# All value projections of the cross attention ahead of its key projections, with the loads and calls ordered for it

## The edit

The table of jobs is reordered: jobs 0 to 3 are the values of sequence 0 and jobs 4 to 7 the values of sequence 1, on banks 4 to 7 both times; jobs 8 to 11 are the keys of sequence 0 on the same banks, jobs 12 to 15 the keys of sequence 1. Waits that name a job by number follow. The first loads change places: sequence 0 before 1, the first value piece ahead of the context and of the keys, the rows early. The lists of calls of all five engines are reordered through the whole kernel, with no call added or removed. On VectorE the first value copy now precedes the splits, on ScalarE the sigmoid precedes them, and on GpSimd the attention masks no longer come first.

```diff
     JOBS = [(0, 0, 0, 4, None), (0, 0, 1, 5, None), (0, 0, 2, 6, None), (0, 0, 3, 7, None),
-            (1, 0, 0, 4, 0), (1, 0, 1, 5, 1), (1, 0, 2, 6, 2), (1, 0, 3, 7, 3),
-            (0, 1, 0, 0, None), (1, 1, 0, 1, None), (0, 1, 1, 5, 5), (1, 1, 1, 0, 8),
-            (0, 1, 2, 1, 9), (1, 1, 2, 5, 10), (0, 1, 3, 0, 11), (1, 1, 3, 1, 12)]
+            (0, 1, 0, 4, 0), (0, 1, 1, 5, 1), (0, 1, 2, 6, 2), (0, 1, 3, 7, 3),
+            (1, 0, 0, 4, 4), (1, 0, 1, 5, 5), (1, 0, 2, 6, 6), (1, 0, 3, 7, 7),
+            (1, 1, 0, 0, None), (1, 1, 1, 1, None), (1, 1, 2, 5, 9), (1, 1, 3, 0, 12)]
...
-        elif i >= 8:
-            pe.wait_ge(c.s_xlo[i - 8], 1)
+        elif is_key:
+            pe.wait_ge(c.s_xlo[at], 1)
...
# SyncE: the loads
-        rec.load(sp, 1)
         rec.load(sp, 0)
+        rec.load(sp, 1)
+        c.load_columns(sp)
+        c.load_piece(sp, WV)
+        c.load_rows(sp)
         c.load_piece(sp, CTX)
-        c.load_columns(sp)
+        c.load_piece(sp, WV + 1)
         c.load_piece(sp, WK)
-        c.load_piece(sp, WK + 1)
-        c.load_piece(sp, WV)
-        c.load_piece(sp, WK + 2)
-        c.load_piece(sp, WV + 1)
         c.load_piece(sp, WV + 2)
         c.load_piece(sp, WV + 3)
...
# GpSimd
-        gqa.pool_masks(pool)
         ret.pool_zero(pool)
         c.pool_identity(pool)
         c.norm_pow(pool, 0, 0)
         c.norm_pow(pool, 1, 0)
         rec.pool_gate_weights(pool)
...
# TensorE, behind rec.pe_transpose, rec.pe_gates and jobs 0 to 4
+        cross.pe_job(pe, 5)
         rec.pe_hT(pe, 0)
         rec.pe_hT(pe, 1)
-        cross.pe_job(pe, 5)
         cross.pe_job(pe, 6)
+        cross.pe_job(pe, 7)
         c.norm_transpose(pe, 0, 1, 0)
-        cross.pe_job(pe, 7)
-        cross.pe_queries(pe, 0)
         cross.pe_job(pe, 8)
-        c.norm_transpose(pe, 1, 1, 1)
-        cross.pe_queries(pe, 1)
-        cross.pe_scores(pe, 0)
         cross.pe_job(pe, 9)
         cross.pe_job(pe, 10)
+        cross.pe_queries(pe, 0)
         cross.pe_job(pe, 11)
+        cross.pe_job(pe, 12)
+        c.norm_transpose(pe, 1, 1, 1)
+        cross.pe_scores(pe, 0)
+        cross.pe_queries(pe, 1)
...
# ScalarE
         rec.act_xT(act)
+        rec.act_sigmoid(act)
         c.hi(act, CTX)
         c.hi(act, WK)
-        c.hi(act, WK + 1)
-        rec.act_sigmoid(act)
-        c.hi(act, WK + 2)
         rec.act_decay(act)
         rec.act_root(act)
+        c.hi(act, WK + 1)
+        c.hi(act, WK + 2)
...
# VectorE
+        rec.dve_stats(dve, 0)
         rec.dve_stats(dve, 1)
-        rec.dve_stats(dve, 0)
         c.norm_apply(dve, 0, 0)
         c.norm_apply(dve, 1, 0)
+        cross.dve_value(dve, 0)
+        rec.dve_coef(dve)
         c.lo(dve, CTX)
         c.lo(dve, WK)
-        rec.dve_coef(dve)
-        c.lo(dve, WK + 1)
-        c.lo(dve, WK + 2)
         rec.dve_gated(dve)
         rec.dve_neg(dve)
-        cross.dve_value(dve, 0)
         cross.dve_value(dve, 1)
...
# VectorE, feed-forward of sequence 1
         ffn.dve_argument(dve, 1, 0)
+        ffn.dve_argument(dve, 1, 1)
         gqa.dve_x(dve, 0)
         ffn.dve_activation(dve, 1, 0)
-        ffn.dve_argument(dve, 1, 1)
+        ffn.dve_activation(dve, 1, 1)
         gqa.dve_key(dve, 4)
+        ffn.dve_add(dve, 1)
+        gqa.dve_rotate(dve, 0)
         gqa.dve_sums(dve, 0)
-        gqa.dve_rotate(dve, 0)
-        ffn.dve_activation(dve, 1, 1)
+        c.norm_stats(dve, 1, 3, 1.0 + F32_EPS, F32_EPS * EPS)
+        c.norm_apply(dve, 1, 3)
         gqa.dve_rotate(dve, 1)
-        ffn.dve_add(dve, 1)
```

More of the change, by code:

```diff
@@ L1747, in _ @@
-        c.load_tables(sp)
-        c.load_piece(sp, GK_CTX)
+        c.load_piece(sp, FFN_IN + 2)
+        c.load_tables(sp)
+        c.load_piece(sp, FFN_IN + 1)
+        c.load_piece(sp, GK_CTX)
+        c.load_piece(sp, FFN_IN + 3)
+        c.load_piece(sp, WO[1])
+        ret.load_weights(sp)
         c.load_piece(sp, FFN_IN + 4)
-        c.load_piece(sp, WO[0])
+        c.load_piece(sp, WO[3])
         c.load_piece(sp, FFN_IN + 5)
+        c.load_piece(sp, GV_CTX)
+        c.load_piece(sp, WO[2])
@@ L1752, in _ @@
+        c.load_piece(sp, GK)
+        c.load_piece(sp, GV)
+        c.load_piece(sp, GQ[3])
         c.load_piece(sp, GQ[2])
[L1753 to L1754 removed]
         c.load_piece(sp, GQ[0])
[L1756 to L1758 removed]
+        c.load_piece(sp, GQ[1])
+        ret.load_projection(sp, 2)
+        c.load_piece(sp, MOE + 1)
         c.load_piece(sp, MOE)
[L1760 to L1761 removed]
@@ L1886, in _ @@
         cross.pe_scores(pe, 2)
-        cross.pe_job(pe, 13)
-        cross.pe_job(pe, 14)
-        cross.pe_job(pe, 15)
+        cross.pe_transpose(pe, 1)
+        cross.pe_project(pe, 0)
+        cross.pe_mix(pe, 1)
+        cross.pe_queries(pe, 4)
         cross.pe_scores(pe, 3)
[L1891 to L1896, removed]
         ret.pe_total(pe, cross)
         gqa.pe_job(pe, 0, cross, ffn)
+        cross.pe_transpose(pe, 2)
+        cross.pe_project(pe, 1)
         cross.pe_mix(pe, 2)
-        cross.pe_project(pe, 1)
+        cross.pe_scores(pe, 4)
+        cross.pe_transpose(pe, 3)
         cross.pe_queries(pe, 5)
-        cross.pe_transpose(pe, 3)
         cross.pe_project(pe, 2)
@@ L1905, in _ @@
         cross.pe_scores(pe, 5)
+        cross.pe_queries(pe, 6)
         cross.pe_project(pe, 3)
+        gqa.pe_keys(pe, 0)
+        cross.pe_queries(pe, 7)
         cross.pe_transpose(pe, 4)
-        cross.pe_queries(pe, 6)
+        ffn.pe_x(pe, 0, cross)
+        cross.pe_scores(pe, 6)
+        ffn.pe_side(pe, 0, 0, 0, cross, ret)
         cross.pe_mix(pe, 4)
[L1910 to L1914, removed]
         ffn.pe_side(pe, 0, 1, 0, cross, ret)
         cross.pe_transpose(pe, 5)
+        ffn.pe_side(pe, 0, 0, 1, cross, ret)
+        gqa.pe_job(pe, 1, cross, ffn)
         ffn.pe_side(pe, 0, 1, 1, cross, ret)
[L1918 to L1921, removed]
+        cross.pe_project(pe, 4)
         ffn.pe_out(pe, 0, 0)
         ffn.pe_out(pe, 0, 1)
-        cross.pe_project(pe, 4)
+        cross.pe_mix(pe, 5)
+        gqa.pe_job(pe, 2, cross, ffn)
         cross.pe_scores(pe, 7)
@@ L2071, in _ @@
         c.hi(act, WQ[1])
+        cross.act_job(act, 8)
+        ret.act_decay(act)
+        cross.act_job(act, 9)
+        cross.act_queries(act, 0)
+        cross.act_job(act, 10)
+        cross.act_job(act, 11)
+        c.norm_hi(act, 1, 1, 1)
         c.hi(act, WQ[2])
-        cross.act_job(act, 4)
-        cross.act_queries(act, 0)
-        cross.act_job(act, 5)
         c.hi(act, WQ[3])
-        c.norm_hi(act, 1, 1, 1)
         cross.act_queries(act, 1)
-        cross.act_job(act, 8)
         cross.act_exp(act, 0)
-        cross.act_job(act, 6)
@@ L2082, in _ @@
-        cross.act_job(act, 7)
-        cross.act_job(act, 9)
-        cross.act_job(act, 11)
-        cross.act_job(act, 10)
+        cross.act_job(act, 12)
+        cross.act_job(act, 13)
+        c.hi(act, GK_CTX)
+        cross.act_queries(act, 2)
         cross.act_probs(act, 0)
-        cross.act_queries(act, 2)
-        c.hi(act, GK_CTX)
         cross.act_exp(act, 1)
-        cross.act_job(act, 12)
+        cross.act_job(act, 14)
+        cross.act_queries(act, 3)
+        cross.act_probs(act, 1)
@@ L2106, in _ @@
+        c.hi(act, GV_CTX)
+        gqa.act_key_squares(act, 0)
         cross.act_probs(act, 3)
         cross.act_queries(act, 5)
-        gqa.act_key_squares(act, 0)
-        gqa.act_weight(act, 0, cross)
+        cross.act_exp(act, 4)
+        c.hi(act, GK)
+        cross.act_queries(act, 6)
         cross.act_exp(act, 5)
+        c.hi(act, GV)
+        gqa.act_keys(act, 0, cross)
+        ffn.act_round_x(act, 0)
         cross.act_probs(act, 4)
-        cross.act_queries(act, 6)
-        ffn.act_round_x(act, 0)
@@ L2144, in _ @@
         ffn.act_square(act, 1, 0)
-        gqa.act_value(act, 3, cross)
-        ffn.act_linear(act, 1, 0)
-        gqa.act_x(act, 0)
-        ffn.act_tanh(act, 1, 0)
         ffn.act_gate(act, 1, 1)
         ffn.act_square(act, 1, 1)
+        gqa.act_value(act, 3, cross)
+        ffn.act_tanh(act, 1, 0)
+        gqa.act_x(act, 0)
+        ffn.act_linear(act, 1, 0)
+        ffn.act_linear(act, 1, 1)
+        ffn.act_tanh(act, 1, 1)
+        moe.act_weight(act, 1, cross)
         gqa.act_key_squares(act, 4)
         gqa.act_squares(act, 0, cross)
-        ffn.act_linear(act, 1, 1)
-        ffn.act_tanh(act, 1, 1)
+        ffn.act_round_out(act, 1)
+        gqa.act_value(act, 5, cross)
+        moe.act_weight(act, 2, cross)
+        moe.act_weight(act, 3, cross)
         gqa.act_squares(act, 1, cross)
+        moe.act_weight(act, 4, cross)
         gqa.act_keys(act, 4, cross)
-        gqa.act_value(act, 5, cross)
-        ffn.act_round_out(act, 1)
-        moe.act_weight(act, 2, cross)
+        ret.act_x(act, 1)
+        moe.act_weight(act, 5, cross)
         gqa.act_queries(act, 0)
+        ret.act_v(act, 1)
         gqa.act_squares(act, 2, cross)
-        ret.act_x(act, 1)
-        ret.act_v(act, 1)
+        ret.act_qk(act, 1)
```

(65 more changed lines are left out.)

372 lines of the change are left out of this document (175 added, 197 removed).

## The computation

```python
x = x + recurrence(layernorm(x))                # gates, exp, scan over 128 rows
x = x + cross_attention(layernorm(x), ctx)      # 16 heads of 128
x = x + ffn_fp8(layernorm(x))                   # gelu(x wg) * (x wl), then w_linear
x = x + retention(layernorm(x))                 # ternary weights
x = x + grouped_query_attention(layernorm(x), ctx)   # 16 heads, 4 kv heads
x = x + experts(layernorm(x))                   # 16 experts, 4 a row, and a shared one

def cross_attention(xq, ctx):                   # per sequence
    q = (xq @ Wq).reshape(128, 16, 128) / sqrt(128)
    k = (ctx @ Wk).reshape(128, 16, 128)
    v = (ctx @ Wv).reshape(128, 16, 128)
    p = softmax(einsum('bqhd,bkhd->bhqk', q, k))
    return einsum('bhqk,bkhd->bqhd', p, v).reshape(128, 2048) @ Wo
```

## The kernel as it stood

| what | before |
|---|---|
| median of 3 runs | 241.88 us |
| the profiled execution | 242.31 us |
| its span, slowest core (all: 236.3 to 240.6) | 240.6 us |
| TensorE matmuls busy | 212.7 us (88%) |
| TensorE weight loads busy | 166.3 us (69%) |
| VectorE busy | 192.2 us (80%) |
| ScalarE busy | 143.3 us (60%) |
| GpSimd busy | 90.9 us (38%) |
| read from HBM | 26.42 MB |
| chain that ended last: TensorE, VectorE, issue, DMA | 51%, 22%, 11%, 7% |

### Profiler output for the unedited kernel

The page is one execution under the profiler, slowest core; times in us unless marked ns, Lnnn a source line. Parts: engine busy times, 40 slices in busy tenths (PEclk is TensorE's granted clock), DMA queues, the critical chain, the costliest instruction groups (busy, mean ns, idle before and its releaser), DMA issues.

```text
span 240.6 us, 5353 instructions; the slowest of 8 cores (236.3 to 240.6 us)
## 1 busy us (share of the span) xinstructions
PE 212.7 (88%) x1960; PEld 166.3 (69%) x1960; DVE 192.2 (80%) x409; ACT 143.3 (60%) x346; POOL 90.9 (38%) x109
## 2 busy tenths in 40 slices
PE   0698999998999999975789999999999999979990
PEld 0546877886988788742467776567779896669980
DVE  2568897878889969689789899998989975675893
ACT  2996576886969792375436739588567671313220
POOL 6400401095151055115465375963535331301420
PEclk9999999999999999999799999999999999988998
DMA  6999979887170020039500004060650000000000
GB/s 129 324 334 341 289 231 329 308 240 246 67 240 3 0 93 0 4 132 280 176 3 0 3 0 135 1 196 0 156 174 3 0 4 0 3 1 3 22 3 22
DMA packets 8665, 27.02 MB, mean 112 GB/s; under 512 B 1088, under 2 KB 1856, under 8 KB 8512
## 3 DMA queue, kind: packets, MB, share of 16 engines
q1 hardware_dynamic: 8640, 26.68, 36.0%
HBM read 26.42 MB, written 0.26 MB: 111 GB/s over the span
## 4 chain that ended last, share of the span: by engine, by line
PE 51%; DVE 22%; issue 11%; DMA 7%; POOL 5%; ACT 3%; DVEq 0%; SPq 0%; POOLq 0%; ACTq 0%
DMA staging_ring<-in_piece 7%; PE ps L76 7%; PE ps L78 7%; PE ps L77 7%; PE ps L660 5%; PE ps L1464 5%; PE ps L1480 4%; PE ps L1007 3%; DVE x_residual L1697 3%; PE ps L642 2%; POOL small L286 2%; DVE oss_weights_then_experts L268 2%; PE ps L1446 2%; DVE x_normed L290 2%; PE ps L966 2%
## 5 line engine op out<-in xcount | busy, mean ns | idle before, releaser
L76 PE MATMUL ps<-xT_parts,oss_weights_then_experts 128*128 128x128 f16 x184 | 33.3, 224 | 0.1
L77 PE MATMUL ps<-xT_parts,oss_weights_then_experts 128*128 128x128 f16 x184 | 33.3, 225 | 0.0
L78 PE MATMUL ps<-xT_parts,oss_weights_then_experts 128*128 128x128 f16 x184 | 33.3, 224 | 0.0
L286 POOL TENSOR_TENSOR small<-small,neghalf 128x1 f32<-128x1 f32 x12 | 9.1, 765 | 46.8 <-DVE small L281 46.8
L268 DVE SCALAR_TENSOR_TENSOR oss_weights_then_experts<-staging_ring,oss_weights_then_experts 128x768 f16<-128x768 f32 (+1 forms) x23 | 24.3, 1074 | 2.1 <-ACT oss_weights_then_experts L257 2.1
L1431 POOL TENSOR_TENSOR oss_keys_values_then_gqa<-oss_keys_values_then_gqa,keys_and_tables 128x1024 f32<-128x1024 f32 x8 | 15.1, 1893 | 26.4 <-DVE keys_and_tables L1426 26.4
L1417 ACT ACTIVATE oss_keys_values_then_gqa<-ps,keys_and_tables 128x256 f32<-128x256 f32 x32 | 17.8, 569 | 5.1 <-DVE keys_and_tables L1406 4.1
L257 ACT ACTIVATE oss_weights_then_experts<-staging_ring 128x768 f16<-128x768 f32 (+1 forms) x23 | 20.1, 914 | 0.9 <-DMA staging_ring<-in_piece 0.8
L1697 DVE SCALAR_TENSOR_TENSOR x_residual<-ps,retention_then_experts,x_residual 128x256 f32<-128x256 f32 x34 | 16.4, 482 | 5.2 <-PE ps L78 3.8
L613 POOL TENSOR_TENSOR work<-work,small 128x512 f32<-128x512 f32 x8 | 8.7, 1091 | 28.3 <-DVE small L608 28.2
L1662 POOL TENSOR_TENSOR retention_then_experts<-gqa_weights,retention_then_experts 128x512 f16<-128x512 f32 (+1 forms) x10 | 10.1, 1011 | 24.5 <-ACT retention_then_experts L1656 24.5
(11 more groups left out here) (258 smaller groups left out, 677.4 us busy)
## 6 DMA issues: line engine op xcount, KB each, us to landing
staging_ring<-in_piece SPq DMA_DIRECT2D x22, 512.0 KB, 8.3
staging_ring<-in_piece SPq DMA_DIRECT2D x17, 384.0 KB, 4.5
gqa_weights<-in_piece SPq DMA_DIRECT2D x8, 512.0 KB, 8.7
oss_weights_then_experts<-in_piece SPq DMA_DIRECT2D x4, 512.0 KB, 10.0
gqa_weights<-in_ret_weights SPq DMA_DIRECT2D x1, 1024.0 KB, 14.3
x_residual<-in_x SPq DMA_DIRECT2D x2, 128.0 KB, 2.8
ctxT_raw<-in_piece SPq DMA_DIRECT2D x1, 256.0 KB, 3.9
out<-x_residual SPq DMA_DIRECT2D x2, 128.0 KB, 1.7
```

The source lines that it names most:

```text
L76: nc.tensor.matmul(out, a[0], b[0], start=start, stop=False, skip_group_check=True)
L77: nc.tensor.matmul(out, a[0], b[1], start=False, stop=False, skip_group_check=True)
L78: return nc.tensor.matmul(out, a[1], b[0], start=False, stop=stop, skip_group_check=True)
```

## On the chip

Run time went up by 7.3%.

The changed kernel takes 259.07 us (median, 258.38 to 259.29), the kernel before beside it 241.55, 241.88, 257.98 and 258.56 us. The ratio is 1.073, 95% interval 1.0698 to 1.0763: 7.3% slower. Executions of the kernel before in which some cores show a lowered granted TensorE clock (those of 258 us) are left out of the ratio, while of the changed kernel there was no execution without such cores.

What follows compares the result with a forecast made beforehand. TensorE was taken to bound the kernel for most of its length; 0.6 + 1.3 - 0.8 + 1.0 + 0.3 = 2.4 us off 241.9 gave 239.5 us, between 234.5 and 243.5 us.

Steps and rivals of the forecast that it cites:

- The step that failed: Whole kernel: same products on the same tiles, so the change can only move TensorE's idle time; 2.4 us gained in sum.
- The slower outcome that the prediction did describe: Attention chain, started 4 us later with little cover, opens gaps that later stages inherit: 244 us; no separate chance given.
- The first chain: Start: first normalized rows and gate weights reach TensorE about 0.6 us sooner, with sequence 0 loaded first and masks moved back.
- Value jobs without a gap: Behind the gates: eight value jobs keep TensorE fed for 14.8 us, to about 27 us, needing nothing from the splits.
- The waits before 60 us: TensorE's wait of 0.85 us at 22 us and part of the others before 60 us vanish, about 1.3 us together.
- the delays forecast at 2 to 4 us: Behind the value jobs: the recurrence's transposes and the first queries come some 2 to 4 us later.
- The price of this: Before 60 us: later transposes and queries, and fewer value jobs as filler in the softmax chain, give back 0.8 us.
- The 1.0 us forecast between 100 and 120 us: Sequence 1's feed-forward, called earlier on VectorE and TensorE, wins back about 1.0 of 5.6 us idle.
- The tail: After 200 us: nearly the same chain of additions, with 8.8 us of TensorE idle time; a gain of 0.3 us.

## Review

### Why the prediction was wrong

**The main cause.** The clock of TensorE fell. In the profiled execution of the changed kernel it was granted 0.81 of full speed from about 16 to 178 us on four cores. Over eleven executions 54 of 88 cores were lowered (mean granted clock under 0.95), some in every execution; in the kernel before 22 of 304 cores were. In the profiled execution the cores that kept their clock end at 235.4 to 239.6 us and the others at 255.5 to 256.7 us. The fall hangs on what the cross attention's float32 value products are fed with: with zeros for their operands, and the same instructions at the same places, none of 80 cores was lowered and the kernel took 242.14 us, against 28 of 48 cores and 258.98 us with real operands on the same chip.

**The step that failed.** The prediction said that the change, which computes the same products on the same tiles, can only move TensorE's idle time, and summed idle time. That put the price of a change in the clock at nothing, while an order of work can change how often the clock falls. The kernel before was profiled at a mean clock of 0.98 to 1.00 on its cores, but one of its three times was 258.56 us beside 241.55 and 241.88 us. This 7% had to be read as a second price that the kernel sometimes pays, and the question whether the change makes it pay more often deserved a chance of its own. Nothing measured by then said which order would. The slower outcome that the prediction did describe, an attention chain that opens gaps and ends at 244 us, is not what happened: the cores that kept their clock ended at 235.4 to 239.6 us.

**Why more often becomes always.** The cores were lowered in pairs (0 and 1, 2 and 3, and so on), and the slowest core is the time. In the kernel before 11 of 152 pairs were lowered. If pairs fall independently, at least one of four does in 1 - (141/152)^4 = 26% of executions; seen were 8 of 38. In the changed kernel 27 of 44 pairs were lowered, which by the same sum leaves (17/44)^4 = 2% of executions untouched. Both are estimates from these counts.

**What of the change does it.** Not the earlier start: with that undone 34 of 48 cores were still lowered. Not the eight value jobs in a row alone: with their table in the kernel before 6 of 32, and in the changed kernel with the loads and the calls of ScalarE and VectorE beside them as before 8 of 40. Not those surroundings alone: with them beside four value jobs 2 of 32. With zeros in the second four value jobs 14 of 48 cores were lowered, and with zeros in the first four 12 of 96, so that leaving out either half of the row lowers the count. What was shown is that real operands in the value products are necessary, that the changed kernel's share needs both halves, and that neither the row of eight nor the new surroundings reach it alone. That the operands act through the current that the products draw was not measured. Why the two together do so is open: the fall comes at 15.5 to 21 us, on many cores before the fifth value job has begun, and no stretch of busy time looked at tells the cores that fell from those that did not (in one execution a core that fell and one that held had TensorE, VectorE and ScalarE all busy for 4.00, 3.93 and 3.92 us between 14 and 18 us). The counts of single runs are small (32 to 96 cores), and the chip of the runs with half the zeros, with the table alone and with the surroundings lowered the kernel before more readily (18 of 152 cores) than the chip of the runs on the start and with zeros in all (4 of 152). The changed kernel was counted only on the latter (28 of 48) and in its first measurement (26 of 40, on a chip that is not recorded), and not beside those runs.

**What the clock costs.** From 15.8 to 178.5 us are 162.7 us, and at 0.81 they would cost a TensorE that never waits 162.7 x 0.19 = 31 us, an estimate. Between the medians of the two groups of cores, 236.5 and 256.1 us, lie 19.6 us. TensorE was busy for 234.9 us on core 4 and for 209.8 us on core 0, 25 us more, and idle for 21.8 and 26.3 us: 4.5 us were paid out of waits.

**The terms of the sum, at full clock.** The first chain was forecast 0.6 us shorter, by loading sequence 0 first and moving the masks back; TensorE's first transposes start at 4.93 us in place of 6.83 us on core 0, 1.9 us earlier, and the gate products at 7.50 us in place of 9.07 us. But those two moves alone in the kernel before gave a ratio of 0.9972 (0.9934 to 1.001), with the gate products of core 0 at 9.77 us: ScalarE waited for the load of the columns until 7.29 us, where the changed kernel, which loads them ahead of the context, has them by 4.98 us. The forecast had no such step. Value jobs without a gap were forecast; four of the eight cores waited 0.59 to 0.94 us in them for a value piece. The waits before 60 us were to shrink by 1.3 us: right, 2.3 us between 24 and 60 us became 0 on core 0. Of the delays forecast at 2 to 4 us, the recurrence's transposes had none (22.33 us after 22.19 us) and the first queries 2.9 us (30.50 after 27.61 us). The price of this was forecast at 0.8 us before 60 us; it came behind it and larger, with TensorE idle for 2.7 us between 60 and 100 us where it had been 0.5. The 1.0 us forecast between 100 and 120 us did not come: 5.6 us idle before, 5.9 after. The tail was forecast 0.3 us shorter: TensorE's idle time behind 200 us went from 8.8 to 8.2 us. The whole was forecast at 1% faster. With the first four value jobs zeroed, in the executions in which all cores held their clock, the new order measured 0.9942 (0.9908 to 0.9975); with all eight zeroed 0.997 (0.9933 to 1.0007). So the gain in idle time was right in direction, as far as the first ratio shows it, and forecast nearly twice too large; the second ratio does not tell it from nothing. It decided nothing.

### What to carry to other kernels

When a kernel on all cores has executions in two groups of times, read the granted clock of every core before anything else: the second group is a cost with a frequency, and a new order can change the frequency without changing the work. Where TensorE's clock falls while it is busy, run the same kernel with zeros in the suspected products; that keeps the order and changes only what the products are fed with, and separates the clock from the schedule in one run. A time taken with zeros in such products can for the same reason be too good: here 242.14 us in place of 258.98 us. Since the slowest core is the time, count lowered cores and not executions when two kernels are compared.

### What the runs showed of the hardware that was not expected

- The granted clock has a level of 0.81 that comes to a busy TensorE, in pairs of cores, within 15.5 to 21 us of the span's start, and in three traces with lowered cores (the changed kernel, its repeat and the one with the late start) it returned at 178 to 180 us whether it had come at 15.8 or at 20.7 us, while TensorE went on as busy as before (core 4 of the changed kernel: 2.00 of 2 us in the stretch of the return, in 19 matmuls where the 2 us before had 5 larger ones). In a fourth, with zeros in the second four value jobs, it came at about 16 us and returned at 176 us.
- A few executions of the kernel before and of the one with the early start alone had a mean clock of 0.81 to 0.83 on two or four cores, so near the level of 0.81 that it seems to have held for nearly the whole span: 269.92, 271.10 and 270.31 us. No trace of them was kept.
- Operands of zeros changed no duration that TensorE's rows show (sixteen value matmuls in 7.10 us against 7.11 us) and removed the lowered clock.
